# Output projection from float16 halves, with the engines' lists laid out anew

### Which function is being tuned?

```python
def taylor_exp(x):                       # [1, x / d^(1/4), vec(x x^T) / (sqrt(2) sqrt(d))]
    ...
def attn(hidden, Wq, Wk, Wv, Wo):        # 32 batches, 256 tokens, 128 wide; 16 heads, d = 16, values 64 wide
    q, k, v = ...                        # projections by Wq, Wk, Wv
    qf, kf = taylor_exp(q), taylor_exp(k)
    A = jnp.tril(jnp.einsum('bhnf,bhmf->bhnm', qf, kf))
    y = jnp.einsum('bhnm,bhme->bhne', A, v)
    z = 1.0 / (jnp.einsum('bhlf,bhlf->bhl', qf, jnp.cumsum(kf, axis=2)) + EPS)
    return (y * z[..., None]).transpose(0, 2, 1, 3).reshape(b, l, 1024) @ Wo
def ffn(x, ...):                         # two of eight experts per batch, chosen by its first token
    _, idx = jax.lax.top_k(x[:, 0, :] @ Wr + br, 2)
    h = gelu(einsum('bsd,bkde->bkse', x, W1[idx]) + b1[idx])
    return sum(einsum('bkse,bkef->bksf', h, W2[idx]) + b2[idx], axis=1) / 2
x = x + attn(_layernorm(x), ...)
x = x + ffn(_layernorm(x), ...)
```

### Which lines change?

Wo is scaled by a power of two and split once into a float16 high and low half, as Wq, Wk and Wv are. For every batch ScalarE copies y to a float16 high part (`high_y`, four copies of 128x512) and VectorE subtracts it from y for the low part (`low_y`, four subtractions). The output projection is then three float16 matmuls in place of one float32 matmul, 48 in all per batch. The scale of the values (`v_scale`) and that of Wo are taken out together where x1 is made. The output projection moves from the second slot to the third, the transpose of the second norm and the router move one iteration later, into the first slot, and the lists of VectorE, ScalarE, GpSimd and SyncE are ordered anew (GpSimd's begins with the first norm's rstd and two masks, then all the picks; SyncE's with the load of x). Wo is loaded ahead of the other late weights. The core of the diff:

```diff
@@ -46,14 +46,14 @@
 
 NORM, HEAD, SUM, OUT, EXP = "first norm", "projections", "row sums", "after attention", "experts"
 SLOTS = [
-    [("q", HEAD), ("rowsum", SUM), ("k", HEAD), ("up", EXP)],
-    [("wo", OUT)],
+    [("q", HEAD), ("rowsum", SUM), ("x2T", EXP), ("k", HEAD), ("router", EXP)],
     [("v0", HEAD), ("v1", HEAD), ("v2", HEAD)],
-    [("x2T", OUT), ("v3", HEAD), ("down", EXP), ("router", OUT), ("xT", NORM)],
+    [("wo", OUT), ("up", EXP)],
+    [("v3", HEAD), ("down", EXP), ("xT", NORM)],
 ]
 BANKS = 3
-WEIGHT_PAIRS = ("qk", "v")
-SAME_BANK = {"router": "down"}
+WEIGHT_GROUPS = ("qk", "v", "o")
+SAME_BANK = {"router": "x2T"}
 
 
 
...
@@ -490,10 +497,16 @@
                 def copy_y(g, ahead, side):
 
                     reach(act, pv_done[g], b + ahead)
-                    if g == 0:
-                        reach(act, unit_done["wo"], b + (ahead - 2))
+                    reach(act, y_split[g], b + (ahead - 2))
                     nc.scalar.activation(y_sb[side][:, 2 * g:2 * g + 2, :], ps_y[:, :, :], ACT.Copy
                                          ).then_inc(y_copied[g], 1)
+
+                def high_y(g):
+
+                    reach(act, y_normed[g], b - 1)
+                    reach(act, unit_done["wo"], b - 2)
+                    nc.scalar.activation(y_hi[:, 2 * g:2 * g + 2, :], y_sb[par][:, 2 * g:2 * g + 2, :], ACT.Copy
+                                         ).then_inc(y_hi_done[g], 1)
 
                 def high_part(c, n):
 
...
@@ -503,31 +516,55 @@
                                          ACT.Copy).then_inc(hi_done[c], 1)
 
                 def copy_v(i):
-                    if isinstance(b, int) and b == -1:
-                        act.wait_ge(scales_done[1], 1)
                     reach(act, unit_done[f"v{i}"], b + 2)
                     nc.scalar.activation(v_sb[nxt][:, i // VC, (i % VC) * 512:(i % VC + 1) * 512], ps(f"v{i}")[:, :],
-                                         ACT.Copy, scale=v_scale[:, 0:1]).then_inc(v_ready[i], 1)
+                                         ACT.Copy).then_inc(v_ready[i], 1)
 
                 if isinstance(b, int) and b == 0:
                     act.wait_ge(scales_done[0], 1)
-                if isinstance(b, int) and b == 2:
-                    act.wait_ge(rest_loaded, 16 * 7)
-                    b2_flat = b2_half[:, :, :].rearrange("p e d -> p (e d)")
-                    nc.scalar.activation(b2_flat, b2_flat, ACT.Copy, scale=1.0 / TOP).then_inc(b2_halved, 1)
                 if it.attends:
                     square(0)
                     square(1)
+                if HEAD in it.parts:
+                    high_part("q", 0)
                 if SUM in it.parts:
                     copy_y(2, 0, nxt)
-                if HEAD in it.parts:
-                    high_part("q", 0)
+                if OUT in it.parts:
+                    high_y(0)
+                if EXP in it.parts:
+                    reach(act, unit_done["x2T"], b - 2)
+                    reach(act, unit_done["up"], b - 3)
+                    nc.scalar.activation(x2T[:, :], ps("x2T")[:, 0:L], ACT.Copy).then_inc(x2T_copied, 1)
                 if SUM in it.parts:
                     reach(act, unit_done["rowsum"], b + 0)
                     reach(act, sums_loaded, times(32, b, -1))
                     nc.scalar.activation(rowsum[:, :], ps("rowsum")[:, :], ACT.Copy).then_inc(rowsum_copied, 1)
                 if HEAD in it.parts:
                     high_part("k", 1)
+                if OUT in it.parts:
+                    high_y(1)
+                if it.attends:
+                    square(2)
+                    square(3)
+                if SUM in it.parts:
+                    copy_y(3, 0, nxt)
+                if OUT in it.parts:
+                    high_y(2)
+                    high_y(3)
+                if HEAD in it.parts:
+                    copy_v(0)
+                    copy_v(1)
+                if it.attends:
+                    square(4)
+                    square(5)
+                if HEAD in it.parts:
+                    copy_v(2)
+                if it.attends:
+                    copy_y(0, 1, par)
+                if isinstance(b, int) and b == 2:
+                    act.wait_ge(rest_loaded, 16 * 6)
+                    b2_flat = b2_half[:, :, :].rearrange("p e d -> p (e d)")
+                    nc.scalar.activation(b2_flat, b2_flat, ACT.Copy, scale=1.0 / TOP).then_inc(b2_halved, 1)
                 if EXP in it.parts:
                     reach(act, unit_done["up"], b - 2)
                     reach(act, unit_done["down"], b - 3)
...
@@ -685,40 +704,60 @@
                     part = y_sb[par][:, 2 * g:2 * g + 2, :]
                     dve.tensor_tensor(part, z_wide[:, 2 * g:2 * g + 2, :], part, ALU.mult).then_inc(y_normed[g], 1)
 
-                if it.attends:
-                    add_one(0)
-                if HEAD in it.parts:
-                    low_part("q", 0)
-                if it.attends:
-                    add_one(1)
-                if OUT in it.parts:
-                    normalise(0)
-                    normalise(1)
+                def low_y(g):
+
+                    reach(dve, y_hi_done[g], b - 1)
+                    reach(dve, unit_done["wo"], b - 2)
+                    dve.tensor_tensor(y_lo[:, 2 * g:2 * g + 2, :], y_sb[par][:, 2 * g:2 * g + 2, :],
+                                      y_hi[:, 2 * g:2 * g + 2, :], ALU.subtract).then_inc(y_split[g], 1)
+
                 if b == -1:
                     maxima(1)
-                if HEAD in it.parts:
-                    low_part("k", 1)
-                if OUT in it.parts:
-                    normalise(2)
-                    normalise(3)
-                if b == -1:
-                    scale_weights(1)
-                    finish_scales(1)
-                    split_weights("v")
-
-                if it.attends:
-                    add_one(2)
+                if it.attends:
+                    add_one(0)
                 if NORM in it.parts:
                     reach(dve, x_loaded[par], times(8, b, 4 - par))
                     reach(dve, xn_done, b + 2)
                     moments(x_in[par], bn1, bn1_done, mv1, mv1_done, b + 3)
                 if b == -2:
                     maxima(0)
-                if it.attends:
-                    add_one(3)
-                    add_keys(0)
+                if OUT in it.parts:
+                    normalise(0)
+                if isinstance(b, int) and b == 0:
+                    maxima(2)
+                if HEAD in it.parts:
+                    low_part("q", 0)
+                if OUT in it.parts:
+                    normalise(1)
+                if b == -1:
+                    scale_weights(1)
+                if isinstance(b, int) and b == 0:
+                    scale_weights(2)
+                if it.attends:
+                    add_one(1)
+                if OUT in it.parts:
+                    low_y(0)
+                if EXP in it.parts:
+                    if isinstance(b, int) and b == 3:
+                        dve.wait_ge(rest_loaded, 16 * 6)
+                    reach(dve, unit_done["router"], b - 2)
+                    dve.tensor_tensor(scores[:, :], ps("router")[0:1, L:L + E], br_sb[:, :], ALU.add).then_inc(scored, 1)
+                    reach_apart(dve, scored, b - 2, consts_done)
+                    dve.max(best[:, :], scores[:, :]).then_inc(best_done, 1)
+                    reach_apart(dve, best_done, b - 2, consts_done)
+                    dve.max_index(best_at[:, :], best[:, :], scores[:, :]).then_inc(chosen, 1)
+                if HEAD in it.parts:
+                    low_part("k", 1)
+                if b == -1:
+                    finish_scales(1)
+                if OUT in it.parts:
+                    normalise(2)
+                if it.attends:
+                    add_one(2)
+                if OUT in it.parts:
+                    normalise(3)
+                    low_y(1)
                 if SUM in it.parts:
-
                     reach(dve, sums_loaded, times(32, b, 0))
                     reach(dve, z_done, b - 1)
                     dve.tensor_scalar(denom[:, :], sums[:, :], 2 * Z_EPS, None, ALU.add).then_inc(denom_done, 1)
...
@@ -726,53 +765,48 @@
...
+                    low_y(2)
+                if b == -1:
+                    split_weights("v")
+                if isinstance(b, int) and b == 1:
+                    split_weights("o")
+                if OUT in it.parts:
+                    low_y(3)
+                if isinstance(b, int) and b == 0:
+                    finish_scales(2)
+                if it.attends:
+                    add_one(3)
                     add_one(4)
                 if NORM in it.parts:
                     reach(dve, unit_done["xT"], b + 2)
                     norm(x_in[par], mv1, rstd1, rstd1_done, xn, xn_done, b + 3)
                 if it.attends:
                     add_one(5)
-                if OUT in it.parts:
```

(114 more changed lines are left out.)

105 lines of the change are left out of this document (32 added, 73 removed).

### Where does the old version spend its time?

The page is one execution under the profiler, slowest core; times in us unless marked ns, Lnnn a source line. Parts: engine busy times, 40 slices in busy tenths (PEclk is TensorE's granted clock), DMA queues, the critical chain, the costliest instruction groups (busy, mean ns, idle before and its releaser), DMA issues. The chain is left out here.

```text
span 697.0 us, 18121 instructions
## 1 busy us (share of the span) xinstructions
PE 654.8 (94%) x5958; PEld 436.0 (63%) x5958; DVE 523.4 (75%) x1279; ACT 460.4 (66%) x739; POOL 355.6 (51%) x651
## 2 busy tenths in 40 slices
PE   2889999999999999999999999999999999999854
PEld 1446666666666666766666666666666766665553
DVE  6576887778788877877887778788877878876621
ACT  1785777676667867766677676667776766677400
POOL 1343555555555555555555555555555555555521
PEclk9899999999999999999999999999999999999976
DMA  3476565666555656655565656555656655554330
GB/s 113 139 219 180 129 164 146 163 170 157 145 140 145 151 152 159 174 149 142 132 163 140 163 161 165 139 144 138 159 145 159 175 157 137 147 141 109 79 76 15
DMA packets 89388, 100.77 MB, mean 145 GB/s; under 512 B 16146, under 2 KB 76818, under 8 KB 85266
## 3 DMA queue, kind: packets, MB, share of 16 engines
q1 hardware_dynamic: 89362, 100.44, 55.4%
HBM read 78.39 MB, written 21.50 MB: 143 GB/s over the span
## 5 line engine op out<-in xcount | busy, mean ns | idle before, releaser
L429 POOL TENSOR_SCALAR_AFFINE_SELECT a_sb<-a_sb 128x512 f32<-128x512 f32 x256 | 186.9, 730 | 188.1 <-DVE a_sb L649 188.1
L487 ACT ACTIVATE a_sb<-ps_s,t_scale 128x768 f32<-128x768 f32 x256 | 223.9, 908 | 80.2 <-PE ps_s L822 79.1
L649 DVE TENSOR_SCALAR a_sb<-a_sb 128x768 f32<-128x768 f32 x256 | 163.4, 639 | 57.4 <-ACT a_sb L487 56.8
L839 PE MATMUL ps_y<-a_sb,v_sb 128*64 128x256 f32 (+1 forms) x2048 | 196.0, 334 | 0.0
L839 PEld LDWEIGHTS ps_y<-a_sb,v_sb 128*64 128x64 f32 x2048 | 127.7, 137 | 57.6 <-issue 21.0
L895 PE MATMUL ps_m<-wo_sb,y_sb 128*128 128x128 f32 x1024 | 123.6, 279 | 0.0
L895 PEld LDWEIGHTS ps_m<-wo_sb,y_sb 128*128 128x128 f32 x1024 | 117.9, 193 | 5.5 <-issue 5.3
L495 ACT ACTIVATE y_sb<-ps_y 128x512 f32<-128x512 f32 x128 | 77.9, 609 | 36.3 <-PE ps_y L839 36.3
L686 DVE TENSOR_TENSOR y_sb<-z_wide,y_sb 128x512 f32<-128x512 f32 x128 | 94.9, 781 | 0.0
L509 ACT ACTIVATE v_sb<-ps_m,v_scale 128x512 f32<-128x512 f32 x128 | 83.4, 711 | 8.3 <-PE ps_m L885 8.3
L655 DVE TENSOR_TENSOR a_sb<-a_sb 128x512 f32<-128x512 f32 x128 | 87.0, 679 | 0.5 <-POOL a_sb L429 0.5
(11 more groups left out here) (75 smaller groups left out, 781.1 us busy)
## 6 DMA issues: line engine op xcount, KB each, us to landing
z_wide<-inverse_sums SPq DMA_DIRECT2D x64, 512.0 KB, 6.6
qk_parts<-qk_parts_sb SPq DMA_DIRECT2D x64, 256.0 KB, 2.2
q_stack<-qk_parts SPq DMA_DIRECT2D x64, 256.0 KB, 3.0
k_stack<-qk_parts SPq DMA_DIRECT2D x64, 256.0 KB, 3.0
x_in<-in_L_attn_hidden_states SPq DMA_DIRECT2D x32, 128.0 KB, 7.2
x_res<-in_L_attn_hidden_states SPq DMA_DIRECT2D x32, 128.0 KB, 6.9
out<-y_out SPq DMA_DIRECT2D x32, 128.0 KB, 2.1
w_sb<-in_L_ffn_W SPq DMA_DIRECT2D x2, 512.0 KB
```

Source lines behind the costliest of these rows:

```text
L429: pool.affine_select(out=blocks, in_=blocks, compare_op=ALU.is_ge, fill=0.0, base=0, pattern=[[0, 2], [0, 2], [1, P]], channel_multiplier= ...
L487: nc.scalar.activation(a_sb[par][:, p, :, P:P + HC], ps_s[p % 2][:, :, 0:HC], ACT.Square, bias=1.0, scale=t_scale[:, 0:1]).then_inc(square ...
L649: dve.tensor_scalar(part, part, 1.0, None, ALU.add).then_inc(one_added[p], 1)
L839: last = pe.matmul(ps_y[i * DV:(i + 1) * DV, p % 2, 0:cols[1] - cols[0]], v_sb[side][:, t, h * DV:(h + 1) * DV], a_sb[side][:, p, i, cols[ ...
```

### What were the times without the change?

| | before |
|---|---|
| time, median of 3 runs | 697.63 us (695.86 to 698.86) |
| time of the profiled execution | 699.17 us |
| span of the profiled execution | 697.0 us |
| TensorE matmul busy | 654.8 us (94%) |
| TensorE weight load busy (overlaps matmul) | 436.0 us (63%) |
| VectorE busy | 523.4 us (75%) |
| ScalarE busy | 460.4 us (66%) |
| GpSimd busy | 355.6 us (51%) |
| granted TensorE clock, mean | 0.977 |

### What was predicted before the run?

TensorE was taken as the bound, its period falling 0.9 us to 19.2 us, with VectorE nearly as full and taking back 0.2 us: 0.7 us x 31 periods = 22 us; 697.6 - 22 + 2 = 678 us, range 667 to 700 us.

### What happened to the run time?

Slower: a run takes 4.8% more time than it did.

The changed kernel takes 731.42 us (median of 4 runs, 728.64 to 732.04), the kernel before 697.68 us (median of 4 runs, 695.86 to 698.86). The ratio is 1.048, with a 95% interval of 1.044 to 1.051: 33.7 us slower.

What follows compares the result with a forecast made beforehand.

Steps and rivals of the forecast that it cites:

- TensorE's bound before, and its saving: Output projection on TensorE: 48 float16 passes take 2.9 us for 3.84, so its binding period falls 0.9 us to 19.2 us.
- weight loads: Risk on TensorE: loads that don't hide behind 128 columns would lengthen its period as VectorE's waits would; no separate chance given.
- half a microsecond: Following the new lists leaves about this long between the last low part of y and the matmul that wants it.
- VectorE's work: Four subtractions at 679 ns add 2.7 us per batch to about 16.1: 18.8 us of a 19.2 us period.
- VectorE's waits: VectorE, nearly as full as TensorE, takes back 0.2 us per batch of the gain, leaving 0.7 us.
- The way to the other side: VectorE keeps 2 us of waits with 18.8 us of work: period 20.8 us, about 719 us; slower overall had 0.17.
- ScalarE's term: Four copies of 128x512 on ScalarE at 609 ns add 2.4 us per batch, 16.7 us in all.
- The ends of the run: Splitting Wo once and the longer chain of the last two batches cost about 2 us.

### Why was the prediction wrong?

**What made the kernel slower.** VectorE became the bound. Its work rose from 16.05 to 20.15 us per batch, more than TensorE's whole period of 20.06 us before, and it is still idle for 1.26 us: 21.41 us per batch. Of the 4.1 us more, 2.69 came with the four subtractions that make the low part of y, and 1.41 with the new order of the lists, in which VectorE's old instructions run beside large operations of GpSimd and last longer. With the four low-part subtractions cut to one column the kernel took 681.0 us instead of 731.4; with GpSimd's masks cut to one column, the rest of the triangle left unmasked, 660.4 us. Either relief was enough to make it faster than the 697.7 us of before.

**TensorE's bound before, and its saving: right.** The prediction took TensorE for full at 20.1 us per batch and 0.06 us for each of 48 float16 matmuls, 2.9 us for 3.84, and so a floor of 19.2 us. They start every 0.056 us, 2.7 us in all, so that their weight loads did hide, which the prediction had named as a risk. With the masks cut TensorE was full at 18.93 us per batch. Of the 1.1 us under before, 0.2 come from the new slots: with the float32 projection they have a period of 19.86 us. That leaves the 0.9 us of the forecast. It also left half a microsecond between the last low part and the matmul that wants it. In the period looked at it is 0.24 us (321.51 to 321.75), and enough: from 200 to 600 us the changed kernel's output projection has no wait for a low part.

**VectorE's work: the first step that failed.** The prediction added 2.7 us for four subtractions to 16.1 us and took the rest of VectorE's instructions to last as long as before: 18.8 us. Putting the four in added 2.69 us. The rest did not stay as it was: the same instructions in the new order need 1.41 us more per batch (measured with the float32 projection under the new lists: 17.46 for 16.05 us), because they now run beside large operations of GpSimd. The 679 ns that the prediction took from the key sums of before were a length that no neighbour had stretched (they lay between 668 and 687 ns). In the changed kernel the key sum takes 885 ns for 679, the first norm's pieces 569 for 343, the addition of one 736 for 644. With the masks cut these fall to 680, 410 and 631, and VectorE's work by 2.5 us, so that 2.5 us of the 20.15 are collisions with masks, some of which the 16.05 of before had too.

**VectorE's waits: the second.** The prediction let VectorE take back 0.2 us per batch, so idle time of about 0.6 us in a period of 19.4. It was 1.26 us: 0.7 a wait for GpSimd's `rstd` (one over the standard deviation) ahead of the second norm, the rest short gaps between VectorE's own small instructions. (The 4 us before, which the prediction called waits for other engines, were 3.3 us of such waits and such gaps.) Had the idle time stayed at 1.26 us beside 18.8 us of work, which no run shows, the period would have been 20.1 us and no gain. The way to the other side that the prediction named, 18.8 us of work with 2 us of waits, 20.8 us and 719 us, had the right engine as the bound and came near the 731.4 us, but not by its terms: the idle time was 0.7 us less than it had and the work 1.35 us more, which no part of the prediction allowed for.

**ScalarE's term: too large, without effect.** The prediction had it rise by 2.4 us to 16.7 us per batch; it rose to 294.81 / 400 x 21.41 = 15.8 us, under the period in either case.

**The ends of the run.** About 2 us more were put down for them. The part behind the last reciprocal of the row sums, which runs once per batch, is 3.1 us shorter than before, and the last reciprocal stands 36.3 us later. The loss is that of the period, and no cost at the ends adds to it.

**Not the cause.** TensorE's longest wait, 1.39 us per batch for the low part of x, looked like a fault of the order; with that part moved ahead of the second norm the wait was gone, another of 1.18 us stood in its place and the time was 721.4 us, 10 of the 34 us, taken from VectorE's idle time. Nor is it the new order by itself: with the float32 projection it takes 686.9 us, 11 us less than before, with 2.4 us of every period idle on VectorE. And the halves under the old lists take 781.4 us: there TensorE waits 2.1 us per batch for the low parts and its granted clock falls to 0.95.

**Left open.** How much of the collisions another order of GpSimd's list would take away was not tried.

### What carries over to other kernels?

A float32 matmul turned into float16 halves moves work from TensorE to the engines that make the halves; add it to the fullest of them and compare with the period that is to be reached, not with the one of before. The share alone does not decide: with the masks cut TensorE stayed full beside a VectorE at 93% of the period (17.62 of 18.93 us), and with the low parts cut it was not full beside one at 88% (17.33 of 19.66 us), where the collisions were still there. VectorE's durations hold only for the neighbours that they were measured beside: when lists are laid out anew, look at what GpSimd does in each stretch, and allow for the stretched durations. When an engine is full, a wait of another engine for it is mostly a symptom: moving it gave 10 of 34 us here and made another wait.

### What did the runs show of the hardware?

Beside GpSimd's masks and other large operations on SBUF, VectorE's 128x512 additions of two SBUF tensors took up to 1.12 us (shortest 0.66), its 128x768 additions of a constant up to 1.11 us (shortest 0.54), and the masks up to 1.08 us (shortest 0.63): both sides lose. Two masks in a row that take 1.99 us have a long operation of VectorE beside them all the time (303.15 to 305.14 us in the timeline of the changed kernel). The Trainium skill, in "SBUF — State Buffer", section "Who interferes with whom", has the two engines contend for one pair of ports when VectorE runs in a 2-port mode or reads two SBUF tensors beside a GpSimd instruction that reads SBUF, the second one blocked until the first is done. The rows agree on which instructions stretch. Subtractions with one operand in PSUM didn't: in the kernel before, from 200 to 600 us, the low parts of q and k ran beside masks, weight picks and the 1.16 us addition of GpSimd (`x_b`), and all stayed between 677 and 692 ns.

The low parts of y, with both operands in SBUF, took 627 to 773 ns in the same window although weight picks of GpSimd ran beside them; there GpSimd paid, its 128x128 copies took a median of 946 ns and up to 1,706 ns, and 294 ns before. On the length of such a wait the rows differ from that sentence of the Trainium skill. In the timelines of the changed kernel an addition of one was under way when a copy of GpSimd began and ended at 318.39 us, yet the copy lasted across two more instructions of VectorE:

```profile
318.15 1.61 POOL L450 COPY w_sel<-w_sb 128x128 f32 x1 [1.59 <-issue]
318.31 0.67 DVE L705 TENSOR_TENSOR y_sb<-z_wide,y_sb 128x512 f32<-128x512 f32 x1
318.92 0.67 DVE L711 TENSOR_TENSOR y_lo<-y_sb,y_hi 128x512 f16<-128x512 f32 x1
```

On TensorE's clock: in the kernel with the halves under the old lists, three waits of 0.55 to 0.80 us within 4 us were followed by some 3 us at 1.2 GHz, with the same matmul every 0.107 us and not every 0.056; the changed kernel, whose longest wait in a period is 1.39 us, kept 1.00 from 200 to 600 us.
